# Expert weights loaded by halves, and the second layer's first batch prepared in quarters

**Profiler page.** One profiled execution on the slowest core, in us unless ns is written; L12 is line 12 of the kernel. 1 busy time (PEld: TensorE's weight loads), 2 busy tenths in 40 slices (PEclk: granted clock), 3 DMA queues, 4 the chain that ended last, 5 costly groups with the idle time before them and its releaser, 6 DMA issues.

```text
span 805.0 us, 9535 instructions
## 1 busy us (share of the span) xinstructions
PE 652.3 (81%) x2985; PEld 469.3 (58%) x2985; DVE 564.2 (70%) x1428; ACT 401.8 (50%) x697; POOL 268.3 (33%) x221
## 2 busy tenths in 40 slices
PE   5578740189889885089989999989899989899897
PEld 2467730168777765055557755567656468555575
DVE  4998768367666654568687678777686976784664
ACT  3455433167666652034357544367444385442573
POOL 6347777300000005647512067302177202242100
PEclk9886755599999996589999999999999999999999
DMA  5621377856776651000000010000000000000000
GB/s 204 209 94 46 134 278 288 304 174 228 262 255 229 223 162 51 22 10 24 20 0 1 1 46 21 13 1 1 29 24 27 0 1 1 27 1 0 1 1 27
DMA packets 22467, 69.26 MB, mean 86 GB/s; under 512 B 4928, under 2 KB 8016, under 8 KB 18128
## 3 DMA queue, kind: packets, MB, share of 16 engines
q1 hardware_dynamic: 18320, 60.24, 21.8%
q0 software_dynamic: 4096, 8.40, 3.3%
HBM read 46.46 MB, written 22.16 MB: 85 GB/s over the span
## 4 chain that ended last, share of the span: by engine, by line
PE 55%; DVE 18%; DMA 10%; POOL 6%; issue 5%; ACT 5%; SPq 1%; DVEq 0%; ACTq 0%; POOLq 0%
PE ps L1547 13%; PE ps L1543 8%; PE ps L1549 8%; PE ps L1800 7%; DMA wbuf<-w_split 6%; PE ps L1551 5%; PE ps L1550 5%; DVE stats L964 3%; PE ps L1788 2%; POOL rows_by_expert L534 2%; PE ps L1816 2%; POOL yb L575 2%; PE ps L1593 2%; DVE ring L1440 2%; DMA raw<-in_w 1%
## 5 line engine op out<-in xcount | busy, mean ns | idle before, releaser
L575 POOL DMA_INDIRECT yb<-y_by_expert,ypos x64 | 61.3, 958 | 176.6 <-DMA y_by_expert<-ysb 160.6
L1547 PE MATMUL ps<-hid,fh 128*128 128x512 f32 x256 | 103.3, 404 | 5.1 <-DVE hid L1424 5.1
L1549 PE MATMUL ps<-hid,fh 128*128 128x512 f32 x256 | 101.4, 396 | 0.0
L615 POOL TENSOR_TENSOR misc<-misc,ring 128x1024 f32<-128x1024 f32 x28 | 66.0, 2357 | 37.0 <-DVE ring L1414 31.2
L534 POOL DMA_INDIRECT rows_by_expert<-h,pos x64 | 69.8, 1090 | 24.5 <-issue 18.5
L1424 DVE TENSOR_TENSOR hid<-ring,hid 128x512 fp32r<-128x512 f32 x56 | 38.6, 689 | 41.3 <-ACT hid L850 39.7
L1317 DVE TENSOR_TENSOR hid<-ring,hid 128x512 fp32r<-128x512 f32 (+1 forms) x46 | 28.1, 611 | 47.2 <-ACT hid L646 47.2
L1547 PEld LDWEIGHTS ps<-hid,fh 128*128 128x128 f32 x256 | 48.1, 188 | 20.9 <-DVE hid L1424 10.3
L1800 PE MATMUL ps<-ring,hn 128*128 128x512 f32 x112 | 55.6, 619 | 5.3 <-DVE ring L1414 5.3
L1816 PE MATMUL ps<-attnT,cmat 128*128 128x512 f32 x128 | 56.9, 593 | 0.0
L1549 PEld LDWEIGHTS ps<-hid,fh 128*128 128x128 f32 x256 | 48.2, 188 | 10.6
(11 more groups left out here) (322 smaller groups left out, 1680.0 us busy)
## 6 DMA issues: line engine op xcount, KB each, us to landing
wbuf<-w_split SPq DMA_DIRECT2D x23, 1024.0 KB, 5.5
w_split<-parts SPq DMA_DIRECT2D x4, 2048.0 KB, 7.7
raw<-in_w SPq DMA_DIRECT2D x8, 512.0 KB, 9.0
xs<-rows_by_expert SPq DMA_DIRECT2D x16, 256.0 KB, 5.3
y_by_expert<-ysb SPq DMA_DIRECT2D x16, 256.0 KB, 5.9
ffn_raw<-in_ffn SPq DMA_DIRECT2D x1, 2816.0 KB, 10.9
rows_by_expert<-zeros SPq DMA_DIRECT2D x9, 256.0 KB, 2.1
xa<-in_x SPq DMA_DIRECT2D x4, 512.0 KB, 6.2
```

The lines of the kernel that those rows point to most:

```text
L575: gp.indirect_dma_start(yb[:, k, t, :], None, ydisp, bass.IndirectOffsetOnAxis(ypos[:, b, k, t:t + 1].bitcast(U32), 0))\
L615: gp.tensor_tensor(asum, asum, ring[:, 2 * (t % 2):2 * (t % 2) + 2, :] .rearrange("p a n -> p (a n)"), ALU.add).then_inc(*pool_asum.raise_(t))
L1547: te.matmul(out_, w(0), x(0), start=first, stop=False)
L1549: return te.matmul(out_, w(0), x(1), start=False, stop=last_)
```

**Old kernel.**

| | value |
|---|---|
| median of 3 runs | 809.7 us |
| profiled execution, its time | 806.68 us |
| its span | 805.0 us |
| PE, DVE, ACT, POOL busy | 81%, 70%, 50%, 33% |
| mean granted TensorE clock | 0.916 |
| `wbuf<-w_split`, 23 loads of 1024 KB, issue to landing | 5.5 us |
| first batch's gathers on GpSimd, start to start | 1.25 us (325.34, 326.59) |

**Reference program.**

```python
# layer 0: modulated norm, linear attention, modulated norm, mixture of 8 experts, top 2
h = _layernorm(x) * (1 + ca) + sa
x = x + ga * _L0_attn_ref(h, ...)
h = _layernorm(x) * (1 + cb) + sb
weights, indices = top_k(h @ gate_w.T + gate_b, 2); weights = softmax(weights)
for e in range(8):
    w_e = sum(weights * (indices == e))
    out = out + w_e * (gelu(h @ w1[e] + b1[e]) @ w2[e] + b2[e])     # 128 -> 512 -> 128
x = x + gb * out
# layer 1: modulated norm, attention over 64 anchors in 16 heads, modulated norm, gated feed-forward
h = _layernorm(x) * (1 + ca) + sa
qk, v = split(h @ W_emb.T)
attn = softmax(qk @ W_anchor.T * 64 ** -0.5)         # per head, over 64 anchors
out = attn @ ((1 / sum_tokens(attn)) * (attn.T @ v))
x = x + ga * (out @ W_out.T + b_out)
h = _layernorm(x) * (1 + cb) + sb
h = silu(h @ w1 * s1) * (h @ w2 * s2)                # weights are ternary, 128 -> 512
h = gelu(h @ h1 * s3); h = gelu(h @ h2 * s4)         # 512 -> 512
x = x + gb * (h @ w3 * s5)                           # 512 -> 128
```

**Change tried.** It loads each tile's weights as two halves of 512 KB with semaphores of their own: the first product's half of tile j+3 once the first product of tile j is done, the second product's half of tile j+2 once the second product of tile j-1 is done. Only tile 0's weights are issued ahead of the wait for the scatters. The loads of `w_emb`, `w_anchor` and `w_out` are issued at j = 10. The maxima over the remainders are taken in six reductions after tiles 4 to 9. In the second layer, the first batch's gathers, combination, norm, modulation and transposes go in four pieces of two 128-token tiles, the last two of them inside the attention loop. Half of the copy of `vout` goes to VectorE, and a table load of ScalarE is issued earlier.

```diff
+def spans(b):
+    return range(G if b else 2 * G)
+def span(s, b):
+    n = T // len(spans(b))
+    return range(s * n, (s + 1) * n)
...
-            def weights(j):
+            def weights(j, i):
                 sp.reg_load(which, expert[0:1, TILE_ORDER[j]:TILE_ORDER[j] + 1])
-                load(f(wbuf[:, j % 3]).rearrange("p w s n -> p (w s n)"),
-                     wsplit[bass.ds(sp.snap(which), 1)].rearrange("o p n -> p (o n)"), m_w[j % 3])
+                load(f(wbuf[:, j % 3, i]).rearrange("p s n -> p (s n)"),
+                     wsplit[bass.ds(sp.snap(which), 1), :, i * 1024:(i + 1) * 1024].rearrange("o p n -> p (o n)"),
+                     (m_w1, m_w2)[i][j % 3])
...
-            for j in range(3):
-                weights(j)
+            for i in range(2):
+                weights(0, i)
             sp.wait_ge(l_dummy, 16)
             sp.wait_ge(l_pad, E * 16)
-            for b in bs:
-                sp.wait_ge(scattered[b], TOP_K * T * 16)
-            for j in range(3):
-                tile_rows(j)
-            load(w_emb[:, :], ins["w_emb"], l_emb)
-            load(w_oa[0:64, 0, 0:A], ins["w_anchor"], l_emb)
-            load(w_oa[64:128, :, :], ins["w_out"], l_emb)
-            for j in tiles_:
+            for b in (B - 2, B - 1):
+                sp.wait_ge(*second_use(scattered, b, TOP_K * T * 16))
+            tile_rows(0)
+            weights(1, 0)
+            tile_rows(1)
+            weights(1, 1)
+            tile_rows(2)
+            weights(2, 0)
+            sp.wait_ge(*mp_x.done(0))
+            tile_rows(3)
+            weights(2, 1)
+            for j in range(NT + 2):
+                if j + 3 < NT:
+                    sp.wait_ge(*mp_f.done((j, HC - 1)))
+                    weights(j + 3, 0)
+                if j + 4 < NT:
+                    sp.wait_ge(*mp_x.done(j + 1))
+                    tile_rows(j + 4)
                 if j >= 2:
                     store_y(j - 2)
-                if j + 3 < NT:
-                    sp.wait_ge(*mp_x.done(j))
-                    tile_rows(j + 3)
-                    sp.wait_ge(*mp_s.done(j))
-                    weights(j + 3)
-            store_y(NT - 2)
-            store_y(NT - 1)
+                if j and j + 2 < NT:
+                    sp.wait_ge(*mp_s.done(j - 1))
+                    weights(j + 2, 1)
+                if j == LATE_LOADS:
+                    load(w_emb[:, :], ins["w_emb"], l_emb)
+                    load(w_oa[0:64, 0, 0:A], ins["w_anchor"], l_emb)
+                    load(w_oa[64:128, :, :], ins["w_out"], l_emb)
...
+            def prepared(s, b):
+                rstd1("L1a", s, b)
+                modulate(s, b)
...
-            gather(0, places)
-            for g in gs2:
-                rstd1("L1a", g, 0)
-                modulate(g, 0)
+            gather(0, places[0:8])
+            prepared(0, 0)
+            gather(0, places[8:10])
+            prepared(1, 0)
+            gather(0, places[10:14])
             for b in bs:
...
+                if b == 0:
+                    gather(0, places[14:16])
+                    prepared(2, 0)
...
+                    if b == 0 and t == 1:
+                        rstd1("L1a", 3, 0)
+                    if b == 0 and t == 2:
+                        modulate(3, 0)
...
+            def rests(i):
+                w, at_ = REST_PARTS[i]
+                if i == 0:
+                    dve.wait_ge(f_lo, 4)
+                v.tensor_reduce(rest[:, i:i + 1], f(w[:, 1, at_:at_ + min(1024, w.shape[2] - at_)]), X, ALU.max,
+                                apply_absolute_value=True).then_inc(u_rest, 1)
...
+                if 0 <= j - REST_FROM < len(REST_PARTS):
+                    rests(j - REST_FROM)
...
-            for i in range(4):
-                last = v.tensor_reduce(rest[:, i:i + 1], f(L1_PARTS[i][0][:, 1, :]), X, ALU.max, apply_absolute_value=True)
...
+            v.tensor_copy(vout[:, 1024:2048], ps[:, 6:8, :].rearrange("p a n -> p (a n)")).then_inc(u_vout, 1)
             dve.wait_ge(l_rows1, 16)
-            for g in gs2:
-                combine(0, g)
-                normalized("L1a", g, 0)
-            for g in gs2:
-                hT_attn(g, 0)
+            combine(0, 0)
+            normalized("L1a", 0, 0)
+            combine(0, 1)
+            hT_attn(0, 0)
+            normalized("L1a", 1, 0)
             neg_max(0, 0)
             neg_max(1, 0)
+            hT_attn(1, 0)
             for b in bs:
                 more = b + 1 < B
                 sums(0, b)
+                if b == 0:
+                    combine(0, 2)
...
                 neg_max(2, b)
+                if b == 0:
+                    normalized("L1a", 2, 0)
...
+                if b == 0:
+                    hT_attn(2, 0)
+                    combine(0, 3)
                 for t in range(4, T + 1):
...
+                    if b == 0 and t == 4:
+                        normalized("L1a", 3, 0)
...
+                    if b == 0 and t == 5:
+                        hT_attn(3, 0)
...
             def second_layer(all_):
                 h2_transposed(0, 0)
-                h2_transposed(1, 0)
                 logits(0, 0)
                 logits(1, 0)
                 max_transposed(0, 0)
                 shift(0, 0)
+                h2_transposed(1, 0)
                 for b in bs:
                     for t in range(T + 2):
+                        if b == 0 and t in (3, 5):
+                            h2_transposed(2 + t // 5, 0)
```

**Estimate beforehand.** TensorE's stops for weights among the experts' tiles and the chain between the layers were taken to bind. 809.7 - 9 (stops) - 15 (earlier first logits) + 6 (attention loop) = 791.7, rounded to 792 us; 8 in 10 within 782 to 801.

**Outcome.** New time over old: 0.9733, so faster.

The changed kernel takes 786.61 us (median of 4 runs, 785.44 to 789.21) against 810.25 us for the kernel before in the same comparison (4 runs, 806.42 to 811.57). The ratio is 0.9733, with a 95% interval of 0.9692 to 0.9774. The profiled execution's span is 784.1 us, 20.9 us under that of before.

The account below looks back on a forecast made before the run.

Parts of the forecast that it names:

- The tiles' stops: Among the experts' tiles: 9 us of TensorE's 12.5 us of stops for weights taken as gained.
- tile 1's weights starting only after the scatters: At the start of the experts' tiles: a cost of about 2 us.
- the moved reductions: Among the experts' tiles: six reductions on VectorE, about 1 us each, may cost 1 or 2 us more.
- the longer notice: Among the experts' tiles: loading each half after its own product gives about two tiles of notice instead of about one.
- The start: Ahead of the experts' tiles: no gain claimed, only tile 1's weights starting after the scatters, at about 2 us.
- The passage: Between the layers, up to the first logits: these start 15 us earlier.
- the quarters: Between the layers: eight gathers ahead of the first root, 10 us less; halved combination, norm and modulation, about 5 us less.
- What the loop gives back: In the attention loop: 6 us lost to VectorE's added combinations, norms and splits, with some waiting on GpSimd.
- The clock: Clock granted after the gap, 0.88 in the attention loop's stretch: should stay about as it was.

**Why the prediction was right in sum and not in its parts.**

The main cause of the measured gain is the loading of the experts' weights. With the new schedule of loads alone the kernel took 789.01 us (ratio 0.977), with the new passage between the layers alone 804.31 us (ratio 0.9937), and with both 786.61 us (ratio 0.9733). In the traces the last expert tile begins its second product 17.2 us earlier, of a span shorter by 20.9 us. TensorE's waits for weights fell from 12.5 us to none.

- **The tiles' stops.** The prediction took 9 of the 12.5 us of stops as gained. The tiles' stretch, from the first transpose of expert rows to the last tile's second product, became 13.4 us shorter. The mechanism was right and the term was too small, because two costs set against it did not come. One was 2 us for tile 1's weights starting only after the scatters: its first product starts 5.2 us after tile 0's, as before. The other was 1 or 2 us for the moved reductions: they take five times 1.21 and once 0.68 us of VectorE, and TensorE is busy 39.89 of 40 us from 185 to 225 us, where they stand. From tile 0's second product to the last tile's it takes 122.6 us with the new loads alone, which leave the reductions where they were, and 122.2 with the whole change. Before it took 136.9, so this part alone gained 14.7 us; ahead of it the changed kernel's trace lost 1.3 us, as the clock was still at half when tile 1's first products ran.
- **Why the stops went.** The prediction gave the longer notice as the reason. It is one of two. With halves issued no earlier than the whole sets had been, and the small matrices of the second layer loaded ahead of the tiles, the time from tile 0's second product to the last tile's fell from 136.9 to 126.8 us and the stops from 12.5 to 3.9. The first product waits for 512 KB, with the other 512 KB queued behind it: the first half landed after 4.6 us (median), the whole set before after 5.5. That kernel also puts rows and stores ahead of the weights, which was not tried by itself. Issuing each half as its own product ends took the 126.8 to 122.6 us and the stops to none (793.73 and 786.04 us for the two kernels). With the small matrices among the tiles, short notice costs 13.2 us instead of 4.2.
- **The start.** The prediction had no gain here. There was one of 3.8 us: the wait for the scatters' landing ended 3.3 us after the last scatter's issue instead of 6.7, with 1 MB of loads beside them instead of 3 MB; the rest is that the last scatter was issued 0.5 us earlier in this trace. With the 3 MB put back alone, the first rows were transposed 3.1 us later and the kernel took 789.01 us. What was forecast as a cost was a gain.
- **The passage.** The prediction had the first logits 15 us earlier by the quarters: 10 for eight gathers fewer ahead of the first root, 5 for the halved combination, norm and modulation. Apart from what came from the tiles, they were 36.0 - 17.2 = 18.8 us earlier. From the last tile to the first combination it went from 28.7 to 13.5 us, 15.2 less, as the gathers left the path altogether; there the preparation of the attention matrices and the copy of `vout` came to stand last. From the first combination to the first logits it went from 11.4 to 7.8 us, 3.6 less. So the first term was too small and the second a little too large.
- **What the loop gives back.** The prediction took 6 us, by counting VectorE's added work against its idle time. It was 15.0 us: the stretch from first logits to first `cmat`, where the attention loop of the first batch ends, grew from 50.3 to 65.3 us. This is the term most mis-sized. VectorE's busy time rose by 11.0 us (36.9 to 47.9), not by the 9 counted; 2.5 of them are its seven scalings, which slowed beside GpSimd. In windows of 50 and 65 us TensorE's busy time went from 46.0 to 52.0 us while the mean granted clock fell from 0.97 to 0.88, and its idle time from 4.0 to 13.0 us. The largest idle item is 7.3 us in two stops: PSUM's bank 0 takes in turn the transposes of the late pieces and those of the attention matrices, and TensorE stood until VectorE had split a piece out of the bank. The splits stood behind scalings of 2.56 and 2.54 us, where an undisturbed one takes 1.26. With the two splits put ahead of a scaling, the stretch shrank by 2.4 us. The counting missed the order of the work: a sum of busy times does not see an engine that stands behind another's queue. How the rest of the 15.0 us divides stays open.
- **The clock.** The prediction said that the clock would stay about as it was, 0.88 in the stretch read. From 335 to 380 us it is 0.95 after the change, but the whole loop now holds more half clock: the clock is 0.77 from 330 to 335 us and 0.68 from 350 to 355, in the windows around and behind its two stops for the splits. Behind each stop six products start 0.43 us apart instead of 0.23, which makes about 2.4 us of the 6.0 of added busy time, by an estimate from these rows; the clock was not tried by itself.

Predicted were 24 us of gains and 6 us back, 18 in all. The traces show 36.0 and 15.0, 21 in all. Both errors were on the low side and mostly cancelled, so that the sum came out near is partly luck. The passage with the loop was taken to be worth 9 us and the loads 9; the traces give 3.8 and 17.2. The 3.8 us are the least certain part: with the old loads the same passage and loop gained 2.2 us in the trace, and the intervals of the ratios with the loads alone (0.9712 to 0.9828) and with both (0.9692 to 0.9774) overlap. Nor is the trace of the loads free of chance: other kernels with the same loads had one stop for weights of up to 1.0 us.

Work moved into the loop was still better there than in one rearrangement ahead of it. With the last two pieces prepared ahead of the loop the kernel took 798.74 us, as ScalarE's copy for the first maximum stood behind the last gathers (a stop of 7.7 us of TensorE), GpSimd's first step of the loop stood behind the last modulations (8.1 us), and the clock was 0.51 from 320 to 340 us.

**What to carry to other kernels.**

Where an engine stops for a load of several parts, give each part its own semaphore and issue it when its own place comes free: stops fell from 12.5 to 3.9 us with halves on the old notice, and to none with the longer notice. Before moving work of a helper engine into a loop, follow each buffer that it shares with the engine that sets the pace, not only the busy shares; here two stops for one PSUM bank took 7.3 us. Bulk loads that nobody needs yet should not stand beside the transfers that everybody waits for: 3 MB instead of 1 MB beside the last scatters cost 3 us, and 1.5 MB among tiles on short notice some 9 us. On long notice the same 1.5 MB cost nothing.

**What the runs showed of the hardware.**

**A VectorE operation takes two to twelve times as long beside GpSimd's.** These are timeline rows of the changed kernel, 324 to 340 us (start us, us, what):

```profile
324.45 1.26 DVE L1512 TENSOR_TENSOR ring<-ring,lrec 128x1024 f32<-128x1024 f32 x1
...
327.90 2.35 POOL L690 TENSOR_TENSOR misc<-misc,ring 128x1024 f32<-128x1024 f32 x1
328.49 0.25 DVE L1507 RECIPROCAL lrec<-lsum 128x16 f32<-128x16 f32 x1
328.78 2.56 DVE L1512 TENSOR_TENSOR ring<-ring,lrec 128x1024 f32<-128x1024 f32 x1
...
336.43 0.96 POOL L642 DMA_INDIRECT yb<-y_by_expert,ypos  x1 [0.30 <-issue]
...
336.82 2.99 DVE L1495 CAST m<-nmax 128x16 fp32r<-128x16 f32 x1
337.42 2.35 POOL L690 TENSOR_TENSOR misc<-misc,ring 128x1024 f32<-128x1024 f32 x1
```

The scaling L1512 takes 1.26 us at 324.45 us and 2.56 us here. The cast of 16 elements takes 0.24 us at 326.87 us and 2.99 us here, and ends at 339.81 us with GpSimd's sum, which ends at 339.77. VectorE's mean for the scaling in the loop rose from 1262 to 1614 ns. The Trainium skill, on the page "SBUF — State Buffer", section "SBUF: two separate sides", says that VectorE and GpSimd share a pair of ports as an exclusive lock, which VectorE needs for an instruction in a two-port mode or, against a GpSimd instruction that reads SBUF, for one with two inputs in SBUF: whoever has it keeps it for the whole instruction and the other blocks. The trace agrees for the scaling, which has two such inputs: 328.78 + 2.56 = 331.34 us, 1.09 us behind the sum's end at 330.25, near a plain scaling's 1.26. The common end of the cast and the sum agrees too, but not the start: the cast began 0.60 us ahead of the sum, while GpSimd was issuing a gather, and no row shows which mode it ran in. The slow scaling and the slow cast both stand in the chain that ended last (328.78 and 336.82). No run here took GpSimd's sums away, so how much of the 15.0 us this costs was not tried.

**Stops of 3.6 to 4.5 us came with half the clock behind them.** With the halves on short notice, the granted clock was 1.00 ahead of the stop of 4.49 us and 0.50 in the 5 us behind it, which is 1.2 GHz. Behind the stops of 3.72 and 3.59 us in the changed kernel's loop six products each start 0.43 us apart instead of 0.23. The stops of 2.1 us and less in the kernel before stand in stretches at 1.00. The Trainium skill, on the page "TensorE: Matmul & The Clock Gate", section "HAM oscillation — how this bites in real kernels", describes matmuls that start cold after each wait for DMA; the trace agrees for the one stop of 4.49 us.

**The median of all landings hides which part lands first.** 1 MB landed in 5.5 us (median) and 512 KB in 5.4, with the DMA share at 0.74 before and 0.91 after in the middle of the tiles. Of two halves issued together the first took 4.6 us and the second 5.6.

**Bulk loads delay the landing of GpSimd's scatters.** In ten traces the wait for the scatters ended 6.0 to 6.7 us after the last one's issue with 3 MB of loads ahead of it, and 3.2 to 3.8 us after it with 1 MB.
